# Small work at batch borders in a new order, and expert rows added into the output in memory

**Profiler page.** How to read it: one execution, slowest core, us unless ns; L and a number is a source line. 1 busy time by engine, 2 the same in 40 slices (tenths; PEclk the granted TensorE clock), 3 DMA queues, 4 the chain that set the end, 5 groups by cost and what they waited for, 6 DMA issues and landing times.

```text
span 1360.0 us, 59301 instructions
## 1 busy us (share of the span) xinstructions
PE 1223.8 (90%) x23920; PEld 1080.8 (79%) x23921; DVE 936.5 (69%) x2662; ACT 712.1 (52%) x1683; POOL 370.1 (27%) x605
## 2 busy tenths in 40 slices
PE   6789988998999899899989989998979999999960
PEld 5578877877887788788778878886879999999950
DVE  6787768776777877777777768776775555555532
ACT  4556555655665665466466555645544444444420
POOL 5301111111111211111111111121354555555546
PEclk9999999999999999999989999999999999999985
DMA  5000000000000000000000000002022222222228
GB/s 214 26 3 12 13 11 11 13 13 9 14 11 11 15 12 11 11 12 16 10 13 10 15 11 12 11 15 95 26 83 57 61 63 63 61 61 63 61 67 342
DMA packets 36324, 55.56 MB, mean 41 GB/s; under 512 B 7600, under 2 KB 26544, under 8 KB 35856
## 3 DMA queue, kind: packets, MB, share of 16 engines
q1 hardware_dynamic: 25744, 29.02, 6.7%
q0 software_dynamic: 9216, 19.17, 4.2%
q10 hardware_dynamic: 1152, 4.19, 0.8%
HBM read 28.33 MB, written 24.02 MB: 38 GB/s over the span
## 4 chain that ended last, share of the span: by engine, by line
PE 74%; DVE 14%; issue 4%; POOL 2%; DMA 2%; ACT 2%; POOLq 0%; SPq 0%; DVEq 0%; ACTq 0%
PE bank L1129 10%; PE bank L1299 9%; PE bank L1130 8%; PE bank L1131 8%; PE bank L1403 6%; PE bank L1279 4%; PE bank L1166 4%; PE bank L1227 4%; PE bank L1264 4%; PE bank L1253 4%; PE bank L1289 3%; PE bank L1396 3%; PE bank L1213 3%; DVE num L841 2%; POOL expert_rows L525 2%
## 5 line engine op out<-in xcount | busy, mean ns | idle before, releaser
L468 POOL COPY xn<-meta 128x2 f32<-128x2 f32 x128 | 25.2, 197 | 738.9 <-PE bank L1264 737.7
L525 POOL DMA_INDIRECT expert_rows<-yt,wdi x136 | 132.1, 971 | 142.6 <-ACT yt L692 108.3
L1129 PE MATMUL bank<-xTh,Wh 128*128 128x256 f32 x512 | 152.6, 298 | 2.2 <-DVE xs L764 1.5
L588 ACT ACTIVATE qs<-qs,cvec 128x128 f32<-128x128 f32 x480 | 146.1, 394 | 11.4 <-DVE cvec L816 11.4
L1131 PE MATMUL bank<-xTl,Wh 128*128 128x256 f32 x512 | 145.6, 284 | 0.1
L1130 PE MATMUL bank<-xTh,Wl 128*128 128x256 f32 x512 | 145.7, 285 | 0.0
L570 ACT ACTIVATE kn<-bank 128x512 f32<-128x512 f32 x128 | 69.3, 593 | 142.8 <-PE bank L1213 142.8
L1299 PEld LDWEIGHTS bank<-WoT,numT 128*128 128x128 f32 x1024 | 129.5, 200 | 11.6 <-issue 5.9
L1129 PEld LDWEIGHTS bank<-xTh,Wh 128*128 128x128 f32 x512 | 98.7, 193 | 50.0 <-issue 43.6
L472 POOL DMA_INDIRECT sorted_tokens<-xn,slot x128 | 124.5, 973 | 40.6 <-POOL xn L468 40.6
L1299 PE MATMUL bank<-WoT,numT 128*128 128x128 f32 x1024 | 133.1, 286 | 0.8 <-ACT numT L581 0.8
(11 more groups left out here) (214 smaller groups left out, 3073.5 us busy)
## 6 DMA issues: line engine op xcount, KB each, us to landing
xt<-sorted_tokens SPq DMA_DIRECT2D x137, 66.0 KB
er<-expert_rows SPq DMA_DIRECT2D x16, 512.0 KB, 8.4
xa<-in_x SPq DMA_DIRECT2D x8, 512.0 KB, 11.7
out<-ot ACTq DMA_DIRECT2D x8, 512.0 KB, 6.6
gu<-in_gate_up_w SPq DMA_DIRECT2D x1, 2816.0 KB, 9.3
expert_rows<-yt,wdi POOLq DMA_INDIRECT x136
sorted_tokens<-xn,slot POOLq DMA_INDIRECT x128, 2.3
wraw<-in_wkq SPq DMA_DIRECT2D x2, 512.0 KB, 5.8
```

The costliest lines, as they stand in the source:

```text
L525: pool.indirect_dma_start(ys_d, bass.IndirectOffsetOnAxis(ap=wdi[:, r:r + 1], axis=0), yt[:, r, :], None).then_inc(f_sc[r], 16)
L588: last = act.activation(q_, q_, ACT.Copy, scale=cvec[:, p:p + 1])
L1129: pe.matmul(dst, ah, bh, start=start, stop=False)
```

**Timings so far.**

- median of 3 runs: 1361.65 us (1357.2 to 1364.88)
- profiled execution: 1361.73 us, its span 1360.0 us, mean granted clock 0.971
- TensorE busy: 1223.8 us, 90% of the span
- VectorE / ScalarE / GpSimd busy: 69% / 52% / 27%
- 140 to 1010 us: attention stage, TensorE busy 94% in 270 to 390 us
- 1013 to 1317 us: tiles of the experts, TensorE busy 294.77 us of 304
- 1317 to 1360 us: last stage, TensorE busy 0 us, 294 GB/s of transfers

**Task.**

```python
xn = _layernorm(x)                                   # x: (8, 1024, 128)
out = x + attn(xn) + ffn(xn)

def attn(X):                                         # H = 16, D_HEAD = 64
    q, k, v = heads(Wq), heads(Wk), heads(Wv)
    q = q / max_n(norm(q)); k = k / max_n(norm(k))   # one number for each head of a batch
    kv = cumsum(k[..., :, None] * v[..., None, :]); ksum = cumsum(k)
    num = cumsum(v) + einsum('bhnd,bhnde->bhne', q, kv)
    den = arange(1, n + 1) + einsum('bhnd,bhnd->bhn', q, ksum)
    return (num / den[..., None]) @ Wo.T + bo

def ffn(x):                                          # NUM_EXPERTS = 8, TOP_K = 2, F = 352
    probs = softmax(x @ router_w)
    w, idx = top_k(probs, 2); w = w / sum(w)
    # each token goes to its two experts:
    # out = sum_k w_k * (silu(x @ gate[idx_k]) * (x @ up[idx_k])) @ down[idx_k]
```

**Modification.** Four things are changed together.

1. At batch borders: the multiplication that spreads the scale of q (`spread`) is issued ahead of `outer` and `keys`; the fourth pair of next-batch chunks is transposed at chunk 5 instead of 6, with the sums of values beside it; the choice of experts moves from chunk 0 to the end of chunk 1 (the logits have two buffers for that), the ranks from chunk 1 to chunk 2, and the scatters of sorted rows wait for one chunk more.
2. The attention rows of a batch are written to the output by SyncE as soon as the batch is done.
3. A tile's scatter adds its rows into the output in memory. Both rows of a token now have the same destination. Scatter i waits for scatter i-2, and also for scatter i-1 where the expert changes between the two tiles: the value to wait for comes from a table, `tile_w`, one entry for each tile, which GpSimd loads into a register.
4. The barrier and the third stage are gone.

```diff
@@ SyncE
+            def attention_rows(b):
+                sp.wait_ge(e_y, CB * (b + 1))
+                sp.dma_start(out[b * N:(b + 1) * N, :].rearrange("(p c) d -> p c d", p=P), xa[:, b * CB:(b + 1) * CB, :]).then_inc(o_out, 16)
...
             load_tile(0, 0)
+            attention_rows(B - 1)
             with sp.Fori(0, TILES // RT) as i4:
...
-            barrier(sp, 1)
-            with sp.Fori(0, B // OB) as b4:
-                for s in range(OB):
-                    b = b4 * OB + s
-                    sp.wait_ge(o_b, ev(1, b - OB))
-                    for k in range(K2):
-                        sp.dma_start(er[:, s, k], ys_d[bass.ds((b + B * k) * N, N), :].rearrange("(p c) d -> p c d", p=P)
-                                     ).then_inc(o_in[s], 16)
@@ GpSimd, loop of tiles
+            pool.wait_ge(f_te, 1)
+            pool.wait_ge(o_out, 16 * B)
             with pool.Fori(0, TILES // RT) as i4:
...
                     pool.wait_ge(f_yt, ev(1, i))
+                    landed = pool.value_load(tile_w[0:1, bass.ds(i, 1)], min_val=16, max_val=16 * (TILES // RT + 2))
+                    pool.wait_ge(f_sc[(r - 2) % RT], 16 * (i4 + 3) if r >= 2 else 16 * (i4 + 2))
+                    pool.wait_ge(f_sc[(r - 1) % RT], landed)
                     pool.sem_inc(s_pass, 1)
-                    pool.indirect_dma_start(ys_d, bass.IndirectOffsetOnAxis(ap=wdi[:, r:r + 1], axis=0),
-                                            yt[:, r, :], None).then_inc(f_sc[r], 16)
+                    pool.indirect_dma_start(out, bass.IndirectOffsetOnAxis(ap=wdi[:, r:r + 1], axis=0),
+                                            yt[:, r, :], None, compute_op=ALU.add).then_inc(f_sc[r], 16)
...
-            barrier(pool, 1)
-
-            with pool.Fori(0, B // OB) as b4:
-                for s in range(OB):
-                    pool.wait_ge(o_in[s], 16 * K2 * (b4 + 1))
-                    pool.tensor_tensor(er[:, s, 0], er[:, s, 0], er[:, s, 1], ALU.add).then_inc(o_a, 1)
@@ VectorE
                 if c > 0:
                     attended(g - 1)
                 if g + 1 < C:
                     state(g + 1)
-                if c == 0:
+                if c == 6 and more:
+                    values_parts(b + 1)
+                if c == 0 and not more:
                     choose(b)
-                    add_bias(b)
-                if c == 1:
-                    place_rows(b)
                 if c == 0:
                     mask(g + 1)
                 if c < CB - 2:
                     mask(g + 2)
+                if c == rank_at(b):
+                    place_rows(b)
+                if c == 0:
+                    add_bias(b)
...
+                    if c == 1:
+                        choose(b)
@@ TensorE
                     project(g - 1)
                     turn(g)
+                    spread(b + 1)
                     outer(g + 1)
                     keys(g + 2)
-                    spread(b + 1)
                     scores(g + 1)
                     continue
-                if c % 2 == 0 and more:
+                if c in (0, 2, 4) and more:
                     transpose_x(G)
                 if g + 2 < C:
                     values(g + 2)
+                if c == 5 and more:
+                    transpose_x(G + 1)
+                if c == 6 and more:
+                    sums(b + 1)
                 if c > 0:
                     project(g - 1)
-                if c == 1:
-                    rank(b)
...
-            barrier(pe, 1)
```

More of the change, by code:

```diff
@@ L24 @@
 SPARE = E + TAIL
+ROWS = B * N + SPARE * P
 RT = 8
-OB = 4
 FT = 3
@@ L40, in build @@
     xs_d = nc.dram_tensor("sorted_tokens", (SLOTS, ROW), f32, kind="Internal").ap()
-    ys_d = nc.dram_tensor("expert_rows", (K2 * B * N + SPARE * P, D), f32, kind="Internal").ap()
+    spare_d = nc.dram_tensor("spare_rows", (RT * P, D), f32, kind="Internal").ap()
     ctx = ExitStack()
@@ L76, in build @@
         tile_e, tile_r = place("tile_e", [P, TILES + 3], i32), place("tile_r", [P, TILES + 3], i32)
+        tile_w = place("tile_w", [P, TILES], i32)
         bns, mv = place("bns", [P, CB, 6]), place("mv", [P, CB, 2])
         tv, tr, tt = place("tv", [P, CB]), place("tr", [P, CB]), place("tt", [P, CB])
-        L, L2, eqw = place("L", [P, CB, E]), place("L2", [P, CB, E]), place("eqw", [P, CB, E])
+        L, L2, eqw = place("L", [P, 2, CB, E]), place("L2", [P, CB, E]), place("eqw", [P, CB, E])
         oh = place("oh", [P, K2, CB, E])
@@ L103, in build @@
         xTh, xTl = place("xTh", [P, NCP, 2, P], f32r), place("xTl", [P, NCP, 2, P], f32r)
-        at[0] += 4 * 4 * NCP * P
+        at[0] += 4 * 4 * NCP * P - 768
         Wvh, Wvl = place("Wvh", [P, H * DH], f32r), place("Wvl", [P, H * DH], f32r)
@@ L155, in build @@
         rowf = place("rowf", [P, TILES + 2])
+        basew, newe = place("basew", [P, TILES // RT, RT]), place("newe", [P, TILES])
         assert at[0] <= shared + 4 * 2 * P * HP * 2
@@ L160, in build @@
         blank2 = place("blank2", [P, E, ROW])
[L162 to L166, removed]
+        assert end_att <= nc.sbuf_usable_end, (end_att, nc.sbuf_usable_end)
         bank = [ctx.enter_context(nc.psum_tensor(f"bank{n}", [P, 512], f32)) for n in range(NB)]
@@ L174, in sem @@
             return sems[name]
-        phase = sem("phase")
         s_pass = sem("s_pass")
@@ L202, in build @@
             ("xT", "xTh", "xTl", "wd", "wi", "g", "u", "sl", "act", "aT", "aTc", "y", "yt"))
-        o_in, o_out = [sem(f"o_in{n}") for n in range(OB)], [sem(f"o_out{n}") for n in range(OB)]
-        o_a, o_b = sem("o_a"), sem("o_b")
+        o_out = sem("o_out")
         f_ms, f_te = sem("f_ms"), sem("f_te")
@@ L215, in start_ahead, with rank_at @@
                 eng.sem_inc(s, n * AHEAD - spare)
-        def barrier(eng, n):
-            eng.drain().then_inc(phase, 1)
-            eng.wait_ge(phase, 5 * n)
         def halves(n):
             return slice(DH * n, DH * n + DH)
+        def rank_at(b):
+            return 2 if b < B - 1 else 1
         def uses_x(G):
@@ L298, in psum_order @@
                     yield from uses_V(g + 2)
+                if c == 5 and more:
+                    yield from uses_x(G + 1)
+                if c == 6 and more:
+                    yield ("VC", b + 1)
                 if c > 0:
                     yield ("O", g - 1)
-                if c == 1:
-                    yield ("R", b)
                 if g + 1 < C:
@@ L310, in psum_order @@
                     yield from uses_S(g + 2)
+                if c == rank_at(b):
+                    yield ("R", b)
                 if more:
@@ L316, in psum_order @@
                         yield from uses_logits(G)
-                    if c == 6:
-                        yield ("VC", b + 1)
                 yield from uses_T(g)
@@ L372, in _ @@
             sp.dma_start(xs_d[E * CAP:SLOTS, :].rearrange("(t p) d -> p t d", p=P), blank[:]).then_inc(z_tail, 16)
+            def attention_rows(b):
+                sp.wait_ge(e_y, CB * (b + 1))
+                sp.dma_start(out[b * N:(b + 1) * N, :].rearrange("(p c) d -> p c d", p=P), xa[:, b * CB:(b + 1) * CB, :]).then_inc(o_out, 16)
+            for b in range(B - 2):
+                attention_rows(b)
             sp.wait_ge(a_n, 2 * B * NCP)
@@ L378, in _ @@
             sp.dma_start(dn[0:F - 2 * P, 2], down_tail).then_inc(f_dn, 16)
+            attention_rows(B - 2)
             for k in range(K2):
@@ L399, in _ @@
                     load_tile(i + 1, (r + 1) % RT)
-            barrier(sp, 1)
-            with sp.Fori(0, B // OB) as b4:
-                for s in range(OB):
-                    b = b4 * OB + s
-                    sp.wait_ge(o_b, ev(1, b - OB))
-                    for k in range(K2):
-                        sp.dma_start(er[:, s, k], ys_d[bass.ds((b + B * k) * N, N), :].rearrange("(p c) d -> p c d", p=P)
-                                     ).then_inc(o_in[s], 16)
-            for s in range(OB):
-                sp.wait_ge(o_out[s], 16 * (B // OB + 1))
+            sp.wait_ge(o_out, 16 * B)
         @block.gpsimd
         def _(pool):
-            start_ahead(pool, (o_a, 1), (f_wi, 1))
-            for t in o_out:
-                pool.sem_inc(t, 16)
+            start_ahead(pool, (f_wi, 1))
             pool.memset(ident[:], 0.0).then_inc(s_pool, 1)
@@ L427, in _ @@
             pool.wait_ge(s_pool, 13)
-            pool.iota(blank[:, :, DST], pattern=[[P, TAIL]], base=K2 * B * N + E * P, channel_multiplier=1,
+            pool.iota(blank[:, :, DST], pattern=[[P, TAIL]], base=B * N + E * P, channel_multiplier=1,
                       allow_small_or_imprecise_dtypes=True).then_inc(s_blank, 2)
@@ L442, in _ @@
             pool.iota(meta[:].rearrange("p (b c) k m -> p b c k m", b=B)[:, :, :, :, 0],
-                      pattern=[[N, B], [1, CB], [B * N, K2]], base=0, channel_multiplier=CB,
+                      pattern=[[N, B], [1, CB], [0, K2]], base=0, channel_multiplier=CB,
```

(65 more changed lines are left out.)

**Forecast.** Bounds in turn: TensorE's ordered program to about 1013 us, TensorE in the tiles to 1313 us, transfers in the last stage. 1361.65 - 14 - 39 + 30 + 3 = 1342 us, between 1312 and 1395 us.

**Effect.** Change in run time: +7.2%.

The changed kernel takes 1459.96 us, the median of 10 runs (1457.02 to 1462.0), against 1362.12 us for the kernel before (10 runs, 1356.03 to 1364.88). The ratio is 1.0724, with a 95% interval of 1.0705 to 1.0743: slower by 7%. The profiled execution has a span of 1459.0 us.

A forecast was written before the change was run, and what follows sets the result against it.

The forecast's parts named there:

- Borders: At 7 batch borders: wait for scaled q covered, choosing experts leaves the busiest chunk; 2 us each, about 14 us won.
- End: After the last scatter: all work behind its landing goes, with 4 us allowed for an adding scatter; 39 us won.
- Tile loads behind the last attention rows: Start of the tiles: tile 1's load behind the last attention rows costs about 3 us.
- Tiles: In the tiles: GpSimd's period becomes 2.36 us and the bound, over TensorE's 2.14; 0.22 us x 136, 30 us lost.
- The way to the other side: Tiles: adding scatter lands after about 5 us, scatter i-2's wait sets 3 us period; about 1429 us (slower over 0.5%: 0.23).
- hides behind two tiles: In the tiles: a landing up to about 3.7 us from a scatter's start is covered by the two-tile distance.

**Why the prediction was wrong.**

The forecast was 1342 us, a gain; the kernel went to 1460 us. The main cause is GpSimd's work per tile: it needed 2.00 us before, hidden behind TensorE's 2.14 us, and needs 3.24 us in the changed kernel. With plain scatters and neither the register load nor the waits for earlier scatters, but everything else of the change in place, the kernel took 1297.93 us, 4.6% below the kernel before; the adding scatter, the load and the waits therefore cost 162 us together. (That kernel shows the price only: it leaves out bringing the expert rows into the output.)

- **Borders (forecast 14 us won): right in direction, too small.** Attention ended 26.8 us earlier, and the wait of the scores for the scaled q, 10.0 us at six borders, left the list of waits. The forecast counted waits and left out the clock. In the trace of before, TensorE's granted clock stood at half (1.2 GHz) for 27 us of this stage, each time right behind a wait at a border; in the changed kernel and in the four kernels of the experiments it stayed at 1.00 from 140 to 880 us. Half of 27 us is an estimate of what that gave back, about 14 of the 26.8 us. That the new order keeps the clock up by taking the waits away fits the traces, but no run separates the two, and at two borders of the kernel before the same wait had no fall right behind it.
- **End (forecast 39 us won): right.** From the last scatter to the end it took 43.0 us before and 6.2 us after.
- **Tile loads behind the last attention rows (forecast 3 us lost): right.** The first transposed tile came 1.8 us later after the last projection, and the first scatter another 1.6 us later.
- **Tiles (forecast 30 us lost, measured 159 us): the step that failed.** That GpSimd's own period becomes the bound was right; its size was not. The prediction put the period at 2.36 us by counting the register load and two waits, and nothing for the adding form of the scatter; for that, it looked only at the time to landing. Two terms were wrong. The load and its wait cost 0.65 us and not 0.36: the load itself 0.31, the register work behind it 0.15, and the steps between them the rest. The wait for the scatter before last added nothing that shows: kept without the load, it left 0.80 us between copy and scatter, against 0.84 us before. With plain scatters and the load kept, the interval was 2.65 us and the time 1374.74 us. The adding scatter costs GpSimd 0.57 us that the sum left out: its record grows from 0.97 to 1.55 us, and the copy that starts before the record ends, from 0.19 to 0.76 us. With adding scatters and no load the interval was 2.57 us and the time 1359.13 us, which just cancels what the rest of the change wins. A smaller term had no place in the sum at all: at eight changes of expert the scatter did wait for the one before it, 0.7 us each, some 6 us.
- **The way to the other side that the prediction named was wrong too, though its 1429 us lay nearer.** It had the landing of an adding scatter, at 5 us, hold back the scatter after next. A landing took 3.2 us, and the intervals show a wait for one only at the eight changes of expert; that it hides behind two tiles was forecast rightly. When every scatter was made to wait for the one before it, the kernel took 1568.64 us at 4.13 us a tile; had landings set the pace already, that would have changed nothing.

The chain of waits pointed to the landings, 25% of the span, because a landing of about 3.15 us ended by chance 0.1 us before the next scatter of a 3.24 us period. What gave it away is the instruction behind the waits, which ran 2.54 us after the previous scatter in an ordinary tile, and the 0.77 us of preparation that a scatter needs after a wait that really held it.

The Trainium skill, page "DMA: Bandwidth & Descriptors", section "Latency and other measured facts", gives about 600 ns as the floor of a tensor_load. Here the load alone took 307 ns on GpSimd's queue (median of 136), and by the measurement it is the load with the register work and the wait behind it that comes to such a figure, 0.65 us.

The same page, section "SWDGE vs HWDGE vs iDMA", says that software on GpSimd computes a transfer's descriptors, and that an accumulating transfer can only be issued that way. The trace agrees as far as it goes: the adding scatter occupies GpSimd for longer and delays its next instruction; no run here shows where inside GpSimd the time goes.

**What to carry to other kernels.**

Before giving the engine that issues transfers another instruction in a loop, compare its own period with that of the bottleneck: GpSimd was busy for 157.2 of 304 us in the tiles, 52%, and yet had only 0.14 us of slack out of 2.14, since queue steps and the preparation of a scatter do not count as busy. An accumulating scatter saves a whole pass over the data, but here it costs the issuing engine 0.57 us for every 128 rows, and guarding it with a value loaded from a table costs about as much again. When the chain of waits names a transfer, look at when the instruction behind the wait ran, and at how long the engine needs from there to the next issue.

**What the runs showed of the hardware that was not expected.**

- An adding scatter of 128 rows of 512 bytes makes 144 packets, a plain one 32: the queue of the scatters moved 24448 packets with adding scatters and 9216 with plain ones, 112 more for each of 136, at the same 19.17 MB. The lines of the pages (packets, MB, share of 16 engines), first of the changed kernel, then of the one with plain scatters and the load:

```profile
q0 software_dynamic: 24448, 19.17, 8.8%
```

```profile
q0 software_dynamic: 9216, 19.17, 4.2%
```

- It landed 3.2 us after its start, a plain one 2.2 us (medians, the last number of each line; first the changed kernel, then plain scatters with the load). What the extra 1 us goes to, no run shows.

```profile
out<-yt,wdi POOLq DMA_INDIRECT x136, 3.2
```

```profile
out<-yt,wdi POOLq DMA_INDIRECT x136, 2.2
```

- The instruction that follows an adding scatter on GpSimd pays for it: a copy of 128 numbers took 0.76 us in place of 0.19 us, in every kernel with adding scatters and in none with plain ones.
- TensorE's clock stood at half (1.2 GHz) for 27 us of the attention stage in the trace of before, each time within 1.2 us of the end of a wait at a batch border; in the changed kernel it stayed at 2.4 GHz from 140 to 985 us.
